# Two of eight attention weight tiles of an image turned by VectorE and a trip through HBM instead of TensorE

### What does this kernel compute?

```python
def _L0_conv_ref(x, norm_w, norm_b, wq, bq, wk, bk, wv, bv, wp, bp):
    ...
    q = _conv1x1(hn, wq, bq).reshape(b, c, n)
    k = _conv1x1(hn, wk, bk).reshape(b, c, n)
    v = _conv1x1(hn, wv, bv).reshape(b, c, n)
    att = jnp.einsum('bci,bcj->bij', q, k) * c ** (-0.5)
    att = jax.nn.softmax(att, axis=2)
    out = jnp.einsum('bcj,bij->bci', v, att).reshape(b, c, h, w)
    return x + _conv1x1(out, wp, bp)
```

### What was edited?

Tiles 4 and 5 of images 0 to 6 are no longer turned by TensorE. VectorE transposes such a tile within blocks of 32 x 32 into one of two places (the fourth slot of `E` and a fifth; the fourth is free, since the tiles now go round in three slots). SyncE writes it to HBM (512 KB) and, when that has landed, reads it back with four loads that put the blocks on the partitions where they belong, into the part of `ETL` that will hold the tile's low part. At tile 0 of the next image ScalarE copies the high part from there into `ETH`, and GpSimd writes the low part in place. `ETL` has another order of elements, so the products read it in 16 pieces of 32 elements, and `et_lo` writes it so. The third quarter of the first half's products moves from the start of the next image to the end of its own, and one quarter now stands before the transposes of x1 at tile 7. Exponential 7 waits for the block transpose of tile 4, with which it shares a slot. Two loads of tables on GpSimd move from tile 7 to tile 2 of image 0.

```diff
-        E = sb("E", [P, 4 * N])
+        E = sb("E", [P, 5 * N])
...
+        def e_tile(t):
+            n = (0, 1, 2, 0, 1, 2, 0, 1)[t]
+            return E[:, n * N:(n + 1) * N]
+        FIRST_HALF, SECOND_HALF = (), (4, 5)
+        MOVED = FIRST_HALF + SECOND_HALF
+        def moved(b, t):
+            return (is_later(b) and t in FIRST_HALF) or (b_is_not_last(b) and t in SECOND_HALF)
...
+        def turns_before(b):
+            return (TILES - len(MOVED)) * b + len(FIRST_HALF) if is_later(b) else 0
+        def turn(b, t):
+            return turns_before(b) + sum(not moved(b, i) for i in range(t))
+        def moves_before(b):
+            return len(MOVED) * b - len(FIRST_HALF) if is_later(b) else 0
+        def move(b, t):
+            return moves_before(b) + sum(moved(b, i) for i in range(t))
...
+        def block_tile(t):
+            n = MOVED.index(t) % 2
+            return E[:, (3 + n) * N:(4 + n) * N]
+        def raw_tile(t):
+            return ETL[:, t * N:(t + 1) * N].bitcast(F32)
+        def raw_rows(t):
+            return raw_tile(t).rearrange("p (s j n) -> p s j n", s=4, j=TILES)
+        def etl_rows(h):
+            return ETL[:, h * TILES * HALF:(h + 1) * TILES * HALF]\
+                .rearrange("p (s j n) -> p s j n", s=16, j=TILES)
+        def eth_rows(t):
+            h, i = t // 4, t % 4
+            return ETH[:, :].rearrange("p (h j m) -> p h j m", h=2, j=TILES)\
+                [:, h, :, i * P:(i + 1) * P].rearrange("p j (s n) -> p s j n", n=32)
...
+        away = nc.dram_tensor("away", (len(MOVED), 4, 32, 4, 2 * P), F32)
...
+            def tokens(b):
                 sp.wait_ge(s["g_hl"], 2 * b)
                 sp.dma_start(XTF[:], xt[bass.ds(b, 1), :, :].rearrange("a p n -> (a p) n"))\
                     .then_inc(s["d_xt"], 16)
+            def move_tiles(b):
+                for t in MOVED:
+                    if moved(b, t):
+                        place = away[MOVED.index(t)]
+                        sp.wait_ge(s["v_tb"], move(b, t) + 1)
+                        sp.dma_start(place.rearrange("a j g n -> (a j) (g n)"), block_tile(t))\
+                            .then_inc(s["d_away"], 16)
+                        sp.wait_ge(s["d_away"], 16 * move(b, t) + 16)
+                        for g in range(4):
+                            sp.dma_start(raw_tile(t)[32 * g:32 * g + 32, :]
+                                         .rearrange("p (a n) -> p a n", a=4),
+                                         place[:, :, g].rearrange("a j n -> j a n"))\
+                                .then_inc(d_back[t], 16)
+            move_tiles(0)
+            with sp.Fori(1, B - 1) as b:
+                tokens(b)
+                move_tiles(b)
+            tokens(B - 1)
+            move_tiles(B - 1)
...
                 for k in range(2):
                     if is_later(b) or t > 0:
-                        pe.wait_ge(s["v_lo"], 2 * (TILES * b + t) + k - 1)
+                        pe.wait_ge(s["v_lo"], 2 * turn(b, t) + k - 1)
                     for j in range(4):
-                        c0 = (t % 4) * N + (4 * k + j) * P
+                        c0 = (4 * k + j) * P
                         ins = pe.transpose(bank(ET_BANK + k)[:, j * P:(j + 1) * P],
-                                           E[:, c0:c0 + P], eye)
+                                           e_tile(t)[:, c0:c0 + P], eye)
                     ins.then_inc(s["p_tr"], 1)
             def values(b, h, c, pv=PV_BANK):
                 if c == 0:
-                    pe.wait_ge(s["v_lo"], 16 * b + 8 * h + 8)
+                    pe.wait_ge(s["v_lo"], 2 * turn(b, 4 * h + 4))
+                    if moved(b, (FIRST_HALF or (8,))[0] if h == 0 else SECOND_HALF[0]):
+                        pe.wait_ge(s["g_lp"], move(b, 4 * h + 4))
                     if pv == PV_BANK and (is_later(b) or h > 0):
                         pe.wait_ge(s["v_ol"], 2 * b + h)
                 if h == 0 and c == 0:
...
                 for j in (2 * c, 2 * c + 1):
                     e0 = (h * TILES + j) * HALF
                     for n, (a, r) in enumerate(passes(VH[:, j, :], VL[:, j, :],
-                                                      ETH[:, e0:e0 + HALF], ETL[:, e0:e0 + HALF])):
-                        ins = mm(bank(pv), a, r, j == 0 and n == 0, j == TILES - 1 and n == 2)
+                                                      ETH[:, e0:e0 + HALF], etl_rows(h)[:, :, j])):
+                        o = bank(pv)
+                        if n == 1:
+                            o = o.rearrange("p (s n) -> p s n", n=32)
+                        ins = mm(o, a, r, j == 0 and n == 0, j == TILES - 1 and n == 2)
...
-                    if prev and t == 0:
-                        values(p, 0, 2)
                     if cur:
                         if t >= 2:
                             pe.wait_ge(s["a_exp"], TILES * b + t - 1)
                         scores(b, t)
-                        if t >= 2:
+                        if t >= 2 and not moved(b, t - 2):
...
                     if t == 7:
                         if not cur:
                             features(0, bank(LAST_U_BANK))
+                        if cur:
+                            values(b, 0, 1)
                         if prev:
                             x1_transposes(p, 1)
-                        if cur:
-                            values(b, 0, 1)
                 if cur:
                     transposes(b, 6)
+                    values(b, 0, 2)
...
             def exp(b, t):
                 act.wait_ge(s["v_mx"], TILES * b + t + 1)
-                act.activation(E[:, (t % 4) * N:(t % 4 + 1) * N], s_bank(t), ACT.Exp,
+                if t == 7 and moved(b, 4):
+                    act.wait_ge(s["v_tb"], move(b, 4) + 1)
+                if t == 2 and is_later(b):
+                    act.wait_ge(s["v_tb"], moves_before(b))
+                act.activation(e_tile(t), s_bank(t), ACT.Exp,
...
+            def moved_hi(b, t):
+                act.wait_ge(d_back[t], 64 * b + (64 if t in SECOND_HALF else 0))
+                act.activation(eth_rows(t), raw_rows(t), ACT.Copy).then_inc(s["a_hp"], 1)
...
+                    if prev and cur and t == 0:
+                        for i in SECOND_HALF:
+                            moved_hi(p, i)
...
-                etl, eth = (e[:, :].rearrange("p (h j n) -> p h j n", h=2, j=TILES)
-                            for e in (ETL, ETH))
                 for k in range(2):
-                    dve.wait_ge(s["a_hi"], 2 * (TILES * b + t) + k + 1)
-                    part = (slice(None), h, slice(4 * k, 4 * k + 4), slice(i * P, (i + 1) * P))
-                    TT(etl[part], bank(ET_BANK + k).rearrange("p (j n) -> p j n", j=4),
-                       eth[part].bitcast(F32), ALU.subtract).then_inc(s["v_lo"], 1)
+                    dve.wait_ge(s["a_hi"], 2 * turn(b, t) + k + 1)
+                    j_ = slice(4 * k, 4 * k + 4)
+                    TT(etl_rows(h)[:, 4 * i:4 * i + 4, j_].rearrange("p s j n -> p j s n"),
+                       bank(ET_BANK + k).rearrange("p (j s n) -> p j s n", j=4, n=32),
+                       eth_rows(t)[:, :, j_].rearrange("p s j n -> p j s n").bitcast(F32),
+                       ALU.subtract).then_inc(s["v_lo"], 1)
+            def turn_blocks(b, t):
+                dve.wait_ge(s["g_scl"], TILES * b + t + 1)
+                if is_later(b) or move(b, t) > 1:
+                    dve.wait_ge(s["d_away"], 16 * move(b, t) - 16)
+                dve.transpose(block_tile(t).rearrange("p (g j n) -> p j g n", g=4, j=TILES),
+                              e_tile(t).rearrange("p (j g n) -> p j g n", g=4, j=TILES))\
+                    .then_inc(s["v_tb"], 1)
...
+                        if moved(b, t - 2):
+                            turn_blocks(b, t - 2)
+                        else:
+                            et_lo(b, t - 2)
...
+            def moved_lo(b, t):
+                pool.wait_ge(s["a_hp"], move(b, t) + 1)
+                low = ETL[:, t * N:(t + 1) * N].rearrange("p (s j n) -> p s j n", s=4, j=TILES)
+                TT(low, raw_rows(t), eth_rows(t).bitcast(F32), ALU.subtract)\
+                    .then_inc(s["g_lp"], 1)
...
+                    if prev and cur and t == 0:
+                        for i in SECOND_HALF:
+                            moved_lo(p, i)
...
-                    if not prev and t == 7:
+                    if not prev and t == 2:
...
```

More of the change, by code:

```diff
@@ L263, in attention_filter_kernel, with b_is_not_last, is_later @@
         PS = ctx.enter_context(nc.psum_tensor("PS", [P, 8 * HALF], F32))
+        def e_tile(t):
[5 more added lines that the diff above has]
+            return (is_later(b) and t in FIRST_HALF) or (b_is_not_last(b) and t in SECOND_HALF)
+        def b_is_not_last(b):
+            return not isinstance(b, int) or b < B - 1
+        def is_later(n):
+            return not isinstance(n, int) or n > 0
+        def turns_before(b):
```

(35 more changed lines are left out.)

### What does the profiler show before the change?

How to read it: one execution, slowest core, us unless ns; L and a number is a source line. 1 busy time by engine, 2 the same in 40 slices (tenths; PEclk the granted TensorE clock), 3 DMA queues, 4 the chain that set the end, 5 groups by cost and what they waited for, 6 DMA issues and landing times.

```text
span 402.1 us, 6805 instructions
## 1 busy us (share of the span) xinstructions
PE 384.7 (96%) x2237; PEld 316.9 (79%) x2237; DVE 287.2 (71%) x555; ACT 242.4 (60%) x446; POOL 207.7 (52%) x151
## 2 busy tenths in 40 slices
PE   4969999999999999999999999999999999989996
PEld 2547688888888888888888888888888766679996
DVE  3769788869895989598868968885977434206564
ACT  1468667747774777566765756774776247464440
POOL 0076737825781587267636744682575131057560
PEclk9999999999999999999999999999999999999999
DMA  4910230010001001000100010001001335026786
GB/s 112 360 57 2 92 145 0 2 52 0 0 10 42 0 0 52 0 0 0 52 0 0 0 52 0 0 0 54 2 0 27 104 91 115 2 52 158 198 220 210
DMA packets 7647, 22.76 MB, mean 57 GB/s; under 512 B 1808, under 2 KB 2576, under 8 KB 7408
## 3 DMA queue, kind: packets, MB, share of 16 engines
q0 software_dynamic: 1952, 9.13, 9.7%
q1 hardware_dynamic: 4384, 12.77, 8.9%
q10 hardware_dynamic: 1296, 0.66, 0.6%
HBM read 14.17 MB, written 4.19 MB: 46 GB/s over the span
## 4 chain that ended last, share of the span: by engine, by line
PE 75%; DVE 9%; ACT 8%; issue 5%; DMA 1%; POOL 1%; DVEq 0%; ACTq 0%
PE PS L400 58%; PE PS L480 9%; PE PS L538 5%; ACT E L877 3%; PE PS L525 2%; DVE ETL L1176 2%; DVE NMX L1161 1%; ACT ETH L886 1%; DVE XTF L1125 1%; DVE HNL L1188 1%; DMA MISC<-in_misc 1%; ACT HNH L860 1%; DVE T L1198 1%; DVE GS L1094 0%; ACT E L908 0%
## 5 line engine op out<-in xcount | busy, mean ns | idle before, releaser
L1476 POOL TENSOR_TENSOR E<-E,RI 128x1024 f32<-128x1024 f32 x64 | 124.7, 1948 | 104.6 <-DVE RI L1166 104.6
L877 ACT ACTIVATE E<-PS,NMX 128x1024 f32<-128x1024 f32 x64 | 71.5, 1118 | 43.4 <-DVE NMX L1161 43.3
L886 ACT ACTIVATE ETH<-PS 128x512 fp32r<-128x512 f32 x128 | 69.6, 597 | 35.3 <-PE PS L480 34.9
L1161 DVE TENSOR_REDUCE NMX<-PS 128x1 f32<-128x1024 f32 x64 | 77.9, 1217 | 14.6 <-PE PS L400 14.5
L1176 DVE TENSOR_TENSOR ETL<-PS,ETH 128x512 fp32r<-128x512 f32 x128 | 82.0, 682 | 4.6 <-ACT ETH L886 3.8
L480 PE MATMUL PS<-MISC,E 128*128 128x128 f32 x512 | 67.4, 274 | 3.7 <-POOL E L1476 2.7
L480 PEld LDWEIGHTS PS<-MISC,E 128*128 128x128 f32 x512 | 58.7, 140 | 15.0 <-POOL E L1476 5.9
L400 PE MATMUL PS<-ETH,VH 128*128 128x512 f32 x128 | 54.2, 423 | 0.2 <-DVE ETL L1176 0.2
L400 PE MATMUL PS<-ETH,VL 128*128 128x512 f32 x128 | 50.3, 393 | 0.0
L400 PE MATMUL PS<-ETL,VH 128*128 128x512 f32 x128 | 50.0, 391 | 0.0
L400 PE MATMUL PS<-KH,QH 128*128 128x512 f32 x128 | 41.5, 405 | 1.7 <-ACT E L877 1.2
(11 more groups left out here) (187 smaller groups left out, 705.8 us busy)
## 6 DMA issues: line engine op xcount, KB each, us to landing
XTF<-in_xt SPq DMA_DIRECT2D x8, 512.0 KB, 3.3
GX<-X POOLq DMA_DIRECT2D x8, 512.0 KB, 4.6
X<-in_x SPq DMA_DIRECT2D x7, 512.0 KB, 8.0
out<-X SPq DMA_DIRECT2D x7, 512.0 KB, 4.7
ETH<-in_synh POOLq DMA_DIRECT2D x1, 1024.0 KB, 5.1
ETH<-in_gam POOLq DMA_DIRECT2D x1, 900.4 KB, 9.2
ANH<-in_anah POOLq DMA_DIRECT2D x1, 896.0 KB, 5.1
ANL<-in_anal POOLq DMA_DIRECT2D x1, 896.0 KB, 6.8
```

What stands on the lines that cost most here:

```text
L877: act.activation(E[:, (t % 4) * N:(t % 4 + 1) * N], s_bank(t), ACT.Exp, bias=NMX[:, t % 2:t % 2 + 1], accum_out=RS[:, t % 4:t % 4 + 1]).th ...
L886: act.activation(et[:, h, 4 * k:4 * k + 4, i * P:(i + 1) * P], bank(ET_BANK + k).rearrange("p (j n) -> p j n", j=4), ACT.Copy).then_inc(s[ ...
L1161: dve.tensor_reduce(NMX[:, t % 2:t % 2 + 1], s_bank(t), AX.X, ALU.max, negate=True)\
L1476: TT(e, e, RI[:, t % 4:t % 4 + 1].broadcast_to([P, N]), ALU.mult)\
```

### What were the times without the change?

| | before |
|---|---|
| time, median of 3 runs | 403.71 us (403.44 to 403.87) |
| profiled execution, span | 402.1 us |
| TensorE busy | 384.7 us (96%) |
| VectorE busy | 287.2 us (71%) |
| ScalarE busy | 242.4 us (60%) |
| GpSimd busy | 207.7 us (52%) |
| chain that ended last | TensorE 75%, VectorE 9%, ScalarE 8% |
| granted TensorE clock | 0.9 or more in all 40 slices of the span |

### Faster or slower?

Slower: a run takes 0.78% more time than it did.

| | before | after |
|---|---|---|
| time, median | 403.58 us (403.44 to 403.87) | 406.88 us (406.45 to 407.01) |
| ratio after / before | | 1.0078, 95% interval 1.0064 to 1.0092 |
| profiled execution, span | 402.1 us | 404.9 us |
| TensorE busy | 384.7 us | 375.4 us |
| GpSimd busy | 207.7 us | 240.5 us |

The kernel became slower by 3.3 us, although TensorE is busy for 9.3 us less. These are the page's first part (busy us, share of the span), its fourth (the chain that ended last) and rows of its fifth and sixth, of the kernel after. L1581 is now the scaling, L1587 the new low pass on GpSimd, L557 the transposes.

A forecast was written before the change was run, and what follows sets the result against it. TensorE was taken to set the time, busy 38.35 of 38.42 us an image. Of 2.1 us an image won, 0.7 and 0.3 are lost, leaving 1.1, 7.7 us in all: 396.0 us, range 389.5 to 403.0.

The forecast's parts named there:

- what TensorE sheds: TensorE's transposes: 112 fewer at 0.132 us each are worth 14.7 us, 2.1 us an image, the most to win.
- VectorE: On VectorE, four subtractions are given up for two block transposes; no time was put on the exchange.
- the close of the trip: Tile 5's HBM trip, back at 164, ends just about level with the next scaling; 0.3 us an image lost.
- GpSimd's two passes weighed by busy time: On GpSimd, two more passes over a tile, about 4 us an image, are held by its idle time.
- waits around the image's end: At an image's end projections wait for the normalised input's low part; moved products fill it partly; 0.7 us an image lost.
- The rival named for the other side: Loads take 7 us or more, high copies delay the next exponential: 3 us an image lost, 409 us; slower 0.17.

### Why was the prediction wrong?

The forecast was 396.0 us, a gain of 7.7; measured were 406.88, a loss of 3.3 us (ratio 1.0078, 1.0064 to 1.0092).

**What caused the measured outcome.** The transposes taken off TensorE were paid back as waits. The largest one stood ahead of the next image's first scaling on GpSimd, which was held up by two chains of equal length. One runs in order: ScalarE copies the high part of tile 4 only behind its feature copies, then GpSimd makes two low passes (the subtractions that leave a tile's low part) of 2.4 us each, then comes the scaling. The other is tile 5's trip: block transpose by VectorE, store, four loads, high copy, low pass. In the steady images (2 to 6, counted from 0) they ended within 0.1 us of each other. With the trip left out alone (and with it the placing of the blocks) the kernel took 405.37 us, with the high copy of tile 4 made earlier alone 407.35, with both 400.36, against 406.88 for the change. So the two chains together hold 6.5 us. Leaving out the trip alone gave back 1.5 us (in image 1, where the trip ended last), the earlier copy alone nothing. This 2 x 2 is what shows the cause; the tie by itself was only read from the timeline. A kernel that loosens both chains and keeps the blocks' placing wasn't run. With both loosened the kernel is 3.2 us faster than before, so the chains are what turned a small gain into a loss. That the gain is 3.2 us and not 14.7 even then has other causes: with no tile moved and the rest as in the change the kernel was already 2.1 us slower (405.63), and much of what the transposes took came back as waits that they had covered.

In the whole kernel, about 11 us lie between the forecast and the result: 4.4 for the two chains (6.5 measured, 7 x 0.3 = 2.1 forecast), 4.5 for what else of the transposes did not come through (405.63 - 400.36 = 5.3 us gained, 14.7 - 4.9 = 9.8 forecast) and 2.1 for layout and order, which the forecast had at nothing.

**Right as busy time, high as a gain: what TensorE sheds.** 112 transposes at 0.132 us were to give 14.7 us. TensorE's time in transposes fell from 67.4 to 52.8 us, by 14.6. But the eight transposes of a tile, 1.03 us of busy time, overlap the products behind them: in the kernel before, those at 166.11 us were followed by a product at 166.90 and that by the next at 167.22, 0.32 us later where 0.23 is usual. So a tile is worth about 0.9 us and an image about 1.8 us (an estimate from these starts), 0.3 us less than the 2.1 of the forecast.

**Right: VectorE.** Two block transposes for four subtractions. A block transpose of 128 x 1024 took 1.23 to 1.25 us, the two subtractions of a tile 1.28, and VectorE's busy time hardly moved (287.2 to 288.3 us). The Trainium skill, "Vector Engine (DVE) Microarchitecture Reference", section 3.8, has the transpose "sustain one element per cycle per lane". The trace is in line with it: 1.2 ns for each of the 1024 elements of a lane, as in the row maximum over as many (1.22 us).

**Wrong: the close of the trip, put at 0.3 us an image.** This is the step that failed. The trip through HBM itself came out as forecast, 8.0 us for store and loads against 7.8 from the issue of the store at 158.95 us to the high copy at 166.78, but by luck: the store took 3.5 us where the forecast had 4.7, the loads 4.4 where it had 3.3. Tile 5 was turned 1.35 us behind the start of the low pass of the normalised input, where the forecast had about 1.5; then SyncE, still busy with the loads of tile 4, issued the store 0.7 us later, and GpSimd's pass over the tile took 2.4 us where "about 2" stood. The forecast then set the end of this chain against the first scaling, which started at 167.69 us and "should now start 1 to 2 us sooner", called the two "just about level" and charged 0.3 us. By its own numbers (164 + 1.1 + 2 = 167.1 against 165.7 to 166.7) the chain was late by 0.4 to 1.4 us; only against the old start was it level, and level with the old place means no gain. Nor did the sum have the other chain, of ScalarE's order and both passes, at all. The scaling started 13.36 us behind the low pass of the normalised input, and 13.15 us behind it in the kernel before, so TensorE, 0.88 us earlier at the image's first scores, waited 0.89 us. With both chains loosened the scaling started at 12.28 us, and the period fell from 38.06 to 37.19 us: the close of the trip and the other chain cost 0.87 us an image, not 0.3.

**Wrong: GpSimd's two passes weighed by busy time.** "About 4 us an image, which its idle time holds": they took 4.8 us, and the idle time did hold them by sum, since GpSimd is busy for 26.93 us of 38.09. But its idle stretch ahead of them, 3.67 us, could not be used, since ScalarE's order released the first pass late, and they then stood in front of the scaling. The Trainium skill, "GPSIMD Engine Reference", section 3.1 "Elementwise", has a two-input pass of 2048 elements at 4497 ns, 1.9 times the 2398 ns measured here for 1024; the trace agrees with it.

**Undersized, and of another kind: waits around the image's end, put at 0.7 us an image.** Even with both chains loosened the period of a steady image was 37.19 us, 0.93 below the 38.12 of the same layout with no tile moved, where about 1.8 us had been shed. So about 0.9 us an image went into other waits, and none of it is the one named, for the low part of the normalised input: in the kernel after, that pass ended at 159.42 us, and the product that reads it came at 159.62 without a wait. The transposes of tiles 4 and 5 had filled waits. Ahead of the output projection 0.43 us between two starts were lost (0.26 of them idle), and the transposes of tile 6 now waited 0.38 us for their own scaling. With tile 4 alone moved the period was 38.05 us, a gain of 0.07 for 0.88 us of transposes, with 0.43 us lost ahead of the output projection and 0.31 around the transposes of tile 6.

**Missing from the sum: the order of the products.** With no tile moved and the rest as in the change the kernel took 405.63 us, 2.1 more than before; with the products back in their old places 404.44. The quarter of products that was moved to the end of its image had covered the copying of k at the start of image 1, where nothing else does: that image's period was 36.64 us with the new order and 35.50 with the old. The steady images don't show it (38.12 and 38.15), which is how a sum made from a steady image misses it. Another 0.9 us came with the three slots and the layout; which of the two, no run tells.

**The rival named for the other side** was that the four loads take 7 us or more instead of 3.3 and the high copies hold up the next image's first exponential, for 409 us (its own numbers, 3 us lost to win 2.1 in seven images, give 410.0). It had the right place, the high copies in ScalarE's order and the loads behind them, but the wrong condition. The loads didn't take 7 us: each landed in 2.8, and the high copy that needs the last of them, issued 1.3 us behind the first, started 4.4 us behind the first issue. The exponential was held up in image 1, by 1.3 us (the row maximum ended at 52.21 us, the exponential started at 53.53, behind the copy at 52.56), and hardly in a steady image (167.66 to 167.74). Even in image 1 it wasn't what came last: the scaling at 56.04 stood behind the low pass. The Trainium skill, "DMA: Bandwidth & Descriptors", section "Anatomy of one DMA — SWDGE (gpsimd) path", gives each transfer of that path about 2.0 us that don't depend on its size; the transfers here were issued by SyncE, another path, and the trace shows the like, 3.0 us for 512 KB and 2.8 us for 128 KB. Time was lost at ordinary durations.

The ledger of a steady image, in us: about 1.8 shed (2.09 by busy time); 0.04 lost to layout and order (38.12 - 38.08), about 0.9 to other waits, where transposes had stood (37.19 - 38.12 + 1.8), 0.87 to the two chains (38.06 - 37.19). The period is 0.02 less than before, so a steady image gains nothing, and what image 1 (2.55 us) and the end (0.5 us) lose is the result. With no tile moved image 1 lost 1.2 us of it and the end 0.7; of the rest of image 1, 1.4 us went when the trip was left out.

### What carries over to other kernels?

When work is taken off the engine that sets the pace, price it by the start of what follows, with and without it, and not by its busy time. Write down for the next points where it must meet the others when their part is ready, and ask if that moves forward too; a chain that is "level" with the old schedule cancels the whole gain. A new chain has to be shorter by what is to be won, each of several parallel chains by itself, and idle time by sum is no proof that a pass fits ahead of the one the pace hangs on. And work that is taken out may have been covering a wait: look at what stands on both sides of it, and of work that is only moved, in the first and last rounds of the loop too.

### What was not expected of the hardware?

Issuing was a visible part of the trip: each of the four 128 KB loads in pieces of 1 KB held SyncE's queue for 0.43 us (four in 1.73 us), the store of 512 KB for 0.36. GpSimd's subtraction of two full tensors took 2.40 us for 128 x 1024, its multiplication by a broadcast column of one value 1.95 us.
